# Causal attention: score matmuls over 64 rows instead of 49, the unused rows zeroed once

## The diff under test

The steps' matmuls contract over all 64 rows of each half instead of the first 49. So that the 15 further rows add nothing, `ks` is set to zero by GpSimd and `qs` by VectorE at the very start, each whole (128 partitions x 8192 elements). ScalarE waits for both, and for the ones, before it issues the DMAs that write row 48 of the keys.

```diff
         @block.gpsimd
         def _(pool):
+            pool.memset(ks[:, :, :, :].bitcast(F32), 0.0).then_inc(ones_set, 1)
             pool.memset(ones[:, :], 1.0).then_inc(ones_set, 1)
...
-            act.wait_ge(ones_set, 1)
+            act.wait_ge(ones_set, 3)
...
         @block.vector
         def _(dve):
+            dve.memset(early["qs"][:, :, :, :].bitcast(F32), 0.0).then_inc(ones_set, 1)
             dve.wait_ge(consts, 96)
...
-                    rows = slice(f * HALF, f * HALF + SROWS + 1)
+                    rows = slice(f * HALF, (f + 1) * HALF)
                     pe.matmul(bank("step", g, k, f)[:, q0:CHUNK], ks[rows, g % NSLOT, piece, kt * P:(kt + 1) * P],
                               qs[rows, g % NSLOT, piece, c * CHUNK + q0:(c + 1) * CHUNK],
                               start=True, stop=True).then_inc(st_done.sem, 1)
```

## What the kernel has to compute

```python
x = L0_attn_x                                  # (4, 2048, 256)
q, k, v = proj(Wq, bq), proj(Wk, bk), proj(Wv, bv)   # 16 heads of 16
for each chunk of 64 queries:
    scores = einsum('bhqd,bhkd->bhqk', qc, k) * 16 ** -0.5
    scores = where(k_pos > q_pos, -inf, scores)
    m = max(scores, axis=-1)
    oc = softmax(scores - m) @ v
```

## Where the time went without the edit

| | us |
|---|---|
| time, median of 3 runs | 4494.87 |
| lowest and highest run | 4493.36, 4502.28 |
| span of the profiled execution | 4502.2 |
| its own time | 4502.28 |
| PE busy | 4329.1 (96%) |
| DVE busy | 3480.2 (77%) |
| ACT busy | 3273.4 (73%) |
| POOL busy | 1363.7 (30%) |

### Its profile

The page is one execution under the profiler, slowest core; times in us unless marked ns, Lnnn a source line. Parts: engine busy times, 40 slices in busy tenths (PEclk is TensorE's granted clock), DMA queues, the critical chain, the costliest instruction groups (busy, mean ns, idle before and its releaser), DMA issues. The chain is left out here.

```text
span 4502.2 us, 90636 instructions
## 1 busy us (share of the span) xinstructions
PE 4329.1 (96%) x31384; PEld 2927.0 (65%) x31384; DVE 3480.2 (77%) x8566; ACT 3273.4 (73%) x7769; POOL 1363.7 (30%) x1829
## 2 busy tenths in 40 slices
PE   8899999999999998799999999999999999999988
PEld 7644444444444443577777777777777777777767
DVE  7699889999988984577777777777777777777745
ACT  2268778777777777587878787776877878787853
POOL 3212222222222222333333333333333333333303
PEclk9889999999999999799999999999999999999989
DMA  8823443333433331100000000010100000000007
GB/s 289 287 42 64 76 97 75 69 55 58 81 71 65 70 62 48 52 25 20 25 20 25 15 20 24 20 52 15 69 25 20 25 20 25 17 27 16 20 18 294
DMA packets 177900, 269.93 MB, mean 60 GB/s; under 512 B 79024, under 2 KB 105264, under 8 KB 176688
## 3 DMA queue, kind: packets, MB, share of 16 engines
q1 hardware_dynamic: 173344, 260.27, 21.3%
q10 hardware_dynamic: 4112, 4.00, 0.4%
HBM read 158.25 MB, written 105.38 MB: 59 GB/s over the span
## 5 line engine op out<-in xcount | busy, mean ns | idle before, releaser
L731 ACT ACTIVATE a_pt<-a_ring 128x512 f32<-128x512 f32 (+3 forms) x2560 | 1168.6, 546 | 335.1 <-PE a_ring L848 325.4
L781 DVE TENSOR_REDUCE a_mx<-a_ring 128x1 f32<-128x512 f32 (+2 forms) x1904 | 1156.8, 667 | 86.5 <-PE a_ring L862 62.7
L1145 POOL TENSOR_TENSOR l_rn<-l_ssm,l_half 128x8 f32<-128x8 f32 x256 | 431.0, 1684 | 1133.7 <-DVE l_ssm L1403 1133.7
L862 PE MATMUL a_ring<-s_ks,s_qs 48*128 48x512 f32 (+3 forms) x2560 | 618.4, 430 | 27.8 <-PEq L136 17.2
L886 PE MATMUL a_ot<-a_pt,a_vt 128*32 128x512 f32 (+3 forms) x5120 | 608.4, 550 | 2.1 <-POOL a_pt L671 1.0
L848 PE MATMUL a_ring<-s_qs,s_ks 49*128 49x512 f32 (+3 forms) x2560 | 605.0, 440 | 1.7 <-DVE a_mx L781 0.2
L1234 ACT ACTIVATE l_pr<-l_pr,l_negm 128x256 f32<-128x256 f32 (+1 forms) x1024 | 505.3, 503 | 2.8 <-DVE l_negm L1455 2.4
L862 PEld LDWEIGHTS a_ring<-s_ks,s_qs 48*128 48x128 f32 x2560 | 299.1, 192 | 308.8 <-DVE a_mx L781 137.0
L848 PEld LDWEIGHTS a_ring<-s_qs,s_ks 49*128 49x128 f32 x2560 | 282.1, 188 | 319.8 <-DVE a_mx L781 111.9
L1250 ACT ACTIVATE l_pr<-l_pr,l_rden 128x256 f32<-128x256 f32 (+1 forms) x1024 | 456.4, 505 | 24.7 <-DVE l_rden L1463 21.8
L1152 POOL TENSOR_TENSOR l_work<-l_work,e_rot 128x512 f32<-128x512 f32 x256 | 345.7, 1350 | 306.5 <-DVE l_work L1411 306.5
(11 more groups left out here) (167 smaller groups left out, 8913.5 us busy)
## 6 DMA issues: line engine op xcount, KB each, us to landing
qk_d<-p_parts SPq DMA_DIRECT2D x16, 2048.0 KB, 10.0
s_qs<-qk_d SPq DMA_DIRECT2D x180, 128.0 KB, 6.8
s_ks<-qk_d SPq DMA_DIRECT2D x180, 128.0 KB, 9.6
e_rot<-rot_s SPq DMA_DIRECT2D x32, 512.0 KB, 3.9
x_d<-l_dx SPq DMA_DIRECT2D x32, 512.0 KB, 2.7
e_xt<-x_d SPq DMA_DIRECT2D x24, 513.0 KB, 4.9
p_x_in<-x SPq DMA_DIRECT2D x16, 512.0 KB, 8.8
x_d<-p_xt SPq DMA_DIRECT2D x16, 512.0 KB, 4.9
```

The lines of the kernel that those rows point to most:

```text
L731: act.activation(pt[:, (g * STEPS + s) % NPT, 2 * piece + f, q0:CHUNK], bank("step", g, k, f)[:, q0:CHUNK], ACT.Exp).then_inc(exp_done.sem, 1)
L781: dve.tensor_reduce(mx[:, pr, f:f + 1, t, kc], ring[:, banks[f], 0:w], AX.X, ALU.max)\
L862: mm = pe.matmul(bank("unit", G, n, f)[:, 0:w], qs[rows, v, pr, q0:q0 + P], ks[rows, v, pr, kc * CHUNK:kc * CHUNK + w], start=True, stop=k ...
L1145: pool.tensor_tensor(out=rn[:, a * HEADS:(a + 1) * HEADS], in0=ssm[:, a * HEADS:(a + 1) * HEADS], in1=half[:, 0:HEADS], op=ALU.pow).then_i ...
```

## Measured

New time over old: 0.9979, so close to no change.

| | before | after |
|---|---|---|
| median, us (10 runs each, measured side by side) | 4499.59 | 4490.42 |
| lowest and highest, us | 4493.36, 4510.96 | 4485.04, 4492.75 |
| span of the profiled execution, us | 4502.2 | 4488.8 |
| median granted clock of TensorE over the runs | 0.974 (29 further runs) | 0.976 (10 runs) |

The ratio is 0.9979, with a 95% interval of 0.997 to 0.9989: 9 us faster. The three runs of before that the prediction started from had a median of 4494.87 us, the ten have 4499.59.

What follows compares the result with a forecast made beforehand. From 230 to 1780 us TensorE and VectorE were both held near their limit, so only TensorE's clock could be won: 4494.9 - 17 (clock) + 2 (memsets) = 4480 us, range 4462 to 4503 us.

Steps and rivals of the forecast that it cites:

- A matmul over 64 rows lasts as long as one over 49: Steps' matmuls on TensorE: 64 rows should take no longer than 49, as 48 and 49 rows give 430 and 440 ns.
- The monitor sees more activity with more rows: TensorE's clock, 230 to 1780 us: its monitor might see more activity with 64 rows of each half than 49.
- What a drop costs: In a 28 us window with a drop, a clock deficit of 3.4 us took 3.1 us of VectorE's work.
- About 32 us could come back. I expect half: 17 us: TensorE's clock, 230 to 1780 us: deficit 46 us, some 11 in the opening; about 32 recoverable, 17 expected.
- The base: The time of the kernel before from which the prediction subtracted and added its terms: 4494.9 us.
- the clock's term: TensorE's granted clock, 230 to 1780 us: 17 us expected back from fewer drops to half.
- The memsets: Kernel start: two memsets of 8192 elements per partition were counted as 2 us added.
- GpSimd's 7.2 us: Kernel start: GpSimd's added memset time, 7.2 us, priced from 2048 elements taking 1.79 us.

## Review

### Why the prediction had the way right and the size wrong

The forecast was 4480 us, 15 us below the 4494.87 us of before, from three terms: nothing for the matmuls, 17 us back from TensorE's clock, 2 us for the memsets. Measured were 4490.42 us against 4499.59, 9 us less (ratio 0.9979, interval 0.997 to 0.9989).

**The main cause.** The change pays through TensorE's granted clock: it falls less often when the score matmuls ahead of the exponential work with 64 rows of each half instead of 49. In the profiles, the time at half clock (1.2 GHz) in the body of the attention fell from 58 to 27 us, and that body became 13.5 us shorter. At equal mean clock (0.976 and 0.977) the kernel before took 4486.99 to 4491.65 us and the one after 4485.04 to 4492.54, so no other gain is to be seen. That it is the rows and not the memsets was shown by taking only the rows back: with the memsets alone the ratio was 1.0001 (0.9992 to 1.001), apart from 0.9979 (0.997 to 0.9989). It was shown by the opposite too: with the other score matmuls, those for the maximum, cut from 48 to 33 rows in the kernel before, each matmul took as long (444 against 443 ns at 512 columns), but the half-clock time of the body was 167 us in the profile of the fastest run, and the median was 4569.77 us, 70 us more, at a ratio of 1.0168. With the further rows in one half only it was 0.9991 (0.9983 to 1.0000). The rows added are zeros, and they count nevertheless.

**A matmul over 64 rows lasts as long as one over 49:** right. 437 ns against 440 on the mean, and 183 ns in the median for the weight load at either. The Trainium skill, "TensorE: Matmul & The Clock Gate", Part 2, says of the weight load that time goes by the columns and the number of rows doesn't matter; the trace agrees.

**The monitor sees more activity with more rows:** right in the main. It was put as something that might be, and was the theory that held. With 49 and 48 rows the clock fell five times in the profile in stretches where TensorE counted as busy for 3.7 to 4.0 of 4 us, and with 64 rows in the steps not once. The forecast took TensorE as busy throughout such a drop. In fact each of the five began within 1 us behind a gap of 0.1 to 0.3 us in TensorE's work; both kernels have 47 such gaps, and with 64 rows no drop stands behind any of them. The Trainium skill, in Part 1 of the same page, says that the gate goes by how busy TensorE has been; with 33 rows TensorE was busy 8.00 of 8 us and yet had 1.2 GHz for 27 us, so here busy time alone does not settle it, and the measurement decides.

**What a drop costs:** right. A deficit of 3.4 us at full clock was read as 3.1 us of VectorE's work, 0.9 to 1, that is about 0.46 us for each us at half clock. Measured in the body: 13.5 us for 31 us, 0.44.

**"About 32 us could come back. I expect half: 17 us":** this is the step that failed, as a term mis-sized. It measured about 11 us by the medians (9.2 won and 1.7 paid at the start) and 13.5 in the profile. It took all of the clock's deficit after the opening as one kind. It is of two. In the profile, 31 us at half clock fell among score matmuls and were the change's to win; all of them went. 27 us at half clock stood beside four folds, the sums over a weight's columns for a later bias, in which TensorE does a column at a time for 2.6 us or more each; steps over 64 rows left them as they were (27 us after). With ten of eleven columns left out of each fold, 3 of those us remained and the kernel fell by a further 12.6 us, the matmuls left out included. The clock rounded to 0.97 (0.03 of 1550 us is 46 us) made the ceiling a little too high as well: 58 us at half clock in the body are 29 us of deficit, not 35. The half was taken without a reason, and half of 32 is 16, not 17. That it came as near as it did is luck: about half of the clock's deficit in the profile happened to be out of the change's reach, and of the other half all came back. How much there is to win also differs from one execution to the next; with 49 rows and the memsets, a profile had only 7 us at half clock among the score matmuls.

**The base:** the forecast started from the median of three runs, 4494.87 us, where ten runs gave 4499.59. Of the 10.4 us between 4480 and 4490.42, that is 4.7; the clock's term makes the other 6.

**The memsets:** 2 us forecast, 1.73 measured, but by another way than the forecast had, so the agreement is luck. Of the parts, GpSimd's 7.2 us was 6.92, and ScalarE's issues ended at 19.74 us, ahead of its first need (22.05), as said. VectorE's, however, was held to end before the constants at 7.83 us; it started at 2.60 and ended at 9.48, and the start waits for VectorE: the first load of tokens, behind its work on the weights, was issued at 11.02 us instead of 9.51. ScalarE's first work then came at 22.05 us instead of 20.32, which is the 1.73 us, and nothing gave it back ahead of the first step (243.9 us against 242.1).

**What stays open.** With the further rows in one half only, the ratio of 0.9991 lies between that of the memsets alone and that of the whole change, but its interval overlaps both. With 64 rows in both kinds of score matmuls the ratio is the change's, 0.9979, and up to 4 us of further gain are not ruled out; that fits with no drop among the score matmuls being left, and doesn't say how the monitor weighs rows. Nor is it shown why a drop stands behind some of the short gaps and not behind others, or how the 12.6 us of the shortened folds divide between the clock and the matmuls left out.

### What to carry to other kernels

Here a matmul over a part of its rows was widened with zero rows at no cost in its own time (437 against 440 ns). Where TensorE is busy but its granted clock falls now and then, the rows are worth a try; taking rows out for economy can cost far more than they seem to weigh (70 us for 15 rows here). Before pricing the clock, list its drops in fine windows and look at what stands in each: only those among the matmuls that change can come back. Before a memset is put into an engine's wait, look at when it can start as well as how long it takes: VectorE's start at 2.60 us made it end at 9.48 us, where the work behind it had begun at 7.83. A smaller memset or another place was not run.

### What was not expected of the hardware

Going from 48 to 33 rows in one of the stage's three kinds of large matmuls, with no change in that matmul's duration at full clock, cost 70 us by the medians (ratio 1.0168), more than seven times what going from 49 to 64 in another kind won. The drops came hardly more often, eleven against nine in the profiles, but they lasted up to 31 us at half clock instead of 3 to 10. All drops among the score matmuls began behind gaps of 0.1 to 0.3 us in TensorE's work, and with 64 rows the same gaps brought none. Rows of zeros kept the clock up, so a row counts whether or not its values do anything. And each of four stretches of about 2.6 us with matmuls of one column, in 1550 us, had 3 to 10 us of half clock beside it; with the stretches cut to 0.38 us, three of the four were gone.
